# Transposed attention scores without the diagonal product: GpSimd zeroes the own key's exponentials

### Which function is being tuned?

```python
attn = jnp.einsum('bhnd,bhmd->bhnm', q, k) * SCALE
attn = attn * (1.0 - temperature[None] * eye)
attn = jax.nn.softmax(attn, axis=-1)
out = jnp.einsum('bhnm,bhmd->bhnd', attn, v)
```

### Which lines change?

The transposed score tiles lose their diagonal product; the score tiles for the maxima keep theirs. After the four exponentials of a step GpSimd writes zeros over the diagonal of the step's tiles with one select (up to 128 partitions by 4 x 128 elements). `weigh` waits for that select and runs in beats 2 and 3 of the next step. GpSimd's side work becomes a stream with a table of its own, and nearly all entries of the other tables move; the diff shows three of these tables in part.

```diff
-Z_TENSOR = [(0, "pv", []), (1, "oT2", ["oT2"]), (3, "aoT", ["aoT0", "aoT1"]), (5, "att0", ["att0"]),
-            (5, "att1", ["att1"]), (27, "x4T", ["x4T0", "x4T1"]), (37, "tree", ["tree"]), (43, "coefT", ["coefT"]),
-            (44, "out0", ["out0"]), (44, "out1", ["out1"])]
...
-Y2_TENSOR = [(0, "x2T", ["x2T0", "x2T1"]), (1, "route", ["route"]), (3, "hotT", ["hotT"]), (4, "hid0", ["hid0"]),
-             (4, "hid1", ["hid1"]), (4, "hid2", ["hid2"]), (4, "hid3", ["hid3"]), (5, "ffn0", ["ffn0"]),
-             (5, "ffn1", ["ffn1"]), (11, "x3T", ["x3T0", "x3T1"]), (13, "q0", ["q0"]), (13, "k0", ["k0"]),
...
+Z_TENSOR = [(2, "pv", []), (6, "oT2", ["oT2"]), (13, "aoT", ["aoT0", "aoT1"]), (15, "att0", ["att0"]),
+            (15, "att1", ["att1"]), (23, "x4T", ["x4T0", "x4T1"]), (25, "tree", ["tree"]), (38, "coefT", ["coefT"]),
+            (42, "out0", ["out0"]), (42, "out1", ["out1"])]
...
+Y2_TENSOR = [(5, "x2T", ["x2T0", "x2T1"]), (6, "route", ["route"]), (13, "hotT", ["hotT"]), (14, "hid0", ["hid0"]),
+             (14, "hid1", ["hid1"]), (14, "hid2", ["hid2"]), (14, "hid3", ["hid3"]), (15, "ffn0", ["ffn0"]),
+             (15, "ffn1", ["ffn1"]), (19, "x3T", ["x3T0", "x3T1"]), (21, "q0", ["q0"]), (21, "k0", ["k0"]),
...
+POOL_SIDE = [(5, "vc2"), (14, "zr"), (14, "r3"), (19, "er"), (57, "vc0"), (57, "du0"), (59, "du15"), (62, "du1"),
+              (62, "allr"), (62, "du2"), (66, "gate0"), (66, "vc1"), (66, "gate1"), (66, "gate2"), (69, "r2")]
...
+            def side(i, pv):
+
+                yield "vc2"
+                g.wait_ge(ao_ready, at(i, "ao_ready", 1))
+                g.sem_inc(waits_apart, 1)
+                copy_values(2)
+                yield "zr"
+                z_rstd(i)
+                yield "r3"
+                rstd(i + 1, 2, linked(y2_pool_links, "y2_pool_links", i + 1))
+                yield "er"
+                link = linked(y1_pool_links, "y1_pool_links", i + 2)
+                y1_head(i + 2, link)
+                yield "vc0"
+                next_values(BODY, i)
+                g.wait_ge(ao_ready, at(i, "ao_ready", 2))
+                g.sem_inc(waits_apart, 1)
+                copy_values(0)
+                yield from y1_rest(i + 2, pv, link, i)
+
+            def without_own(i, n, pv):
+
+                grp, j = divmod(n, NT)
+                w = width(j)
+                job = f"ST{GH * grp + GH - 1}_{j}"
+                g.wait_ge(pv.free(job), pv.freed(job))
+                g.sem_inc(waits_apart, 1)
+                own = PT[0:w, GH * (n % 2):GH * (n % 2) + GH, 128 * j:128 * j + w]
+                g.affine_select(out=own, in_=own, compare_op=ALU.not_equal, fill=0.0, base=0,
+                                pattern=[[0, GH], [-1, w]], channel_multiplier=1).then_inc(diag_zeroed, 1)
...
             with g.Fori(0, B) as i:
-                g.wait_ge(ao_ready, at(i, "ao_ready", 1))
-                g.sem_inc(waits_apart, 1)
-                copy_values(2)
-                z_rstd(i)
-                rstd(i + 1, 2, linked(y2_pool_links, "y2_pool_links", i + 1))
-                link = linked(y1_pool_links, "y1_pool_links", i + 2)
-                y1_head(i + 2, link)
-                next_values(BODY, i)
-                g.wait_ge(ao_ready, at(i, "ao_ready", 2))
-                g.sem_inc(waits_apart, 1)
-                copy_values(0)
-                y1_rest(i + 2, View(BODY, i), link, i)
+                pv = View(BODY, i)
+                beat = Beats(side(i, pv), POOL_SIDE)
+                for n in range(STEPS):
+                    beat(GH * n + GH)
+                    without_own(i, n, pv)
+                beat(BEATS + 1)
             z_rstd(B)
...
-                a.wait_ge(pv.free(job), pv.freed(job))
-                a.sem_inc(last_exp, 1)
                 beat(BEATS)
...
-                t.wait_ge(last_exp, at(n, "last_exp", AHEAD))
+                t.wait_ge(diag_zeroed, at(n, "diag_zeroed", AHEAD))
                 for c in range(2):
                     weigh(n, STEPS - 1, c)
...
-            def without_diagonal(pv, job, w, j, starts, n_rows, left, right):
+            def scores(pv, job, w, j, starts, n_rows, left, right, diagonal):
 
                 t.wait_ge(pv.free(job), pv.vacant(job))
                 for c, c0 in enumerate(starts):
-                    lo, hi = max(128 * j, c0), min(128 * j + w, c0 + CW)
+                    lo, hi = (max(128 * j, c0), min(128 * j + w, c0 + CW)) if diagonal else (0, 0)
                     ins = t.matmul(pv.slot(job)[0:w, c, 0:CW], lhsT=left[0:n_rows, 128 * j:128 * j + w],
                                    rhs=right[0:n_rows, c0:c0 + CW], start=True, stop=lo >= hi)
...
-                without_diagonal(pv, f"S{hd}_{j}", width(j), j, (0, T - CW), KD, Qs[:, hd, :], Ks[:, hd, :])
+                scores(pv, f"S{hd}_{j}", width(j), j, (0, T - CW), KD, Qs[:, hd, :], Ks[:, hd, :], True)
...
-                    without_diagonal(pv, f"ST{hd}_{j}", width(j), j, (0, CW), KD + 2, Ks[:, hd, :], Qs[:, hd, :])
+                    scores(pv, f"ST{hd}_{j}", width(j), j, (0, CW), KD + 2, Ks[:, hd, :], Qs[:, hd, :], False)
                     later, s = ahead(b)
                     maxima_product(s, i + later, pv)
-                    if n > 0 and hh == 1:
+                    if n > 0 and hh == 2:
                         if (n - 1) % NT == 0:
                             t.wait_ge(pv_taken, at(i, "pv_taken", (n - 1) // NT + 1))
                             t.sem_inc(waits_apart, 1)
-                        last_job = f"ST{GH * ((n - 1) // NT) + GH - 1}_{(n - 1) % NT}"
-                        t.wait_ge(pv.free(last_job), pv.freed(last_job))
+                        t.wait_ge(diag_zeroed, at(i, "diag_zeroed", n + AHEAD))
                         t.sem_inc(waits_apart, 1)
-                    if n > 0 and hh % 2 == 1:
-                        weigh(i, n - 1, hh // 2)
+                    if n > 0 and hh > 1:
+                        weigh(i, n - 1, hh - 2)
```

More of the change, by code:

```diff
@@ L84, in m_jobs @@
     return jobs
-Z_TENSOR = [(0, "pv", []), (1, "oT2", ["oT2"]), (3, "aoT", ["aoT0", "aoT1"]), (5, "att0", ["att0"]),
-            (5, "att1", ["att1"]), (27, "x4T", ["x4T0", "x4T1"]), (37, "tree", ["tree"]), (43, "coefT", ["coefT"]),
-            (44, "out0", ["out0"]), (44, "out1", ["out1"])]
-Z_SCALAR = [(3, "aoT"), (27, "x4T"), (38, "gelu"), (43, "coefT")]
-Z_VECTOR = [(0, "take"), (1, "heads_a"), (1, "heads_b"), (5, "att0"), (5, "att1"), (13, "ln4"), (37, "tree"),
-            (42, "coef"), (44, "out")]
@@ L102 @@
-VAL_TENSOR = [(48, "v0", ["v0"]), (50, "v1", ["v1"])]
-VAL_SCALAR = [(48, "v0"), (50, "v1")]
-Y1_TENSOR = [(13, "xnT", ["xnT0", "xnT1"]), (15, "xz0", ["xz0"]), (19, "xz1", ["xz1"]), (31, "xz2", ["xz2"]),
[3 rows of a table removed]
[L108 to L111, removed]
[5 rows of a table removed]
+Z_TENSOR = [(2, "pv", []), (6, "oT2", ["oT2"]), (13, "aoT", ["aoT0", "aoT1"]), (15, "att0", ["att0"]),
+            (15, "att1", ["att1"]), (23, "x4T", ["x4T0", "x4T1"]), (25, "tree", ["tree"]), (38, "coefT", ["coefT"]),
+            (42, "out0", ["out0"]), (42, "out1", ["out1"])]
@@ new lines @@
+Z_SCALAR = [(13, "aoT"), (23, "x4T"), (29, "gelu"), (38, "coefT")]
+Z_VECTOR = [(4, "take"), (6, "heads_a"), (6, "heads_b"), (15, "att0"), (15, "att1"), (20, "ln4"), (25, "tree"),
+            (31, "coef"), (42, "out")]
+Y2_TENSOR = [(5, "x2T", ["x2T0", "x2T1"]), (6, "route", ["route"]), (13, "hotT", ["hotT"]), (14, "hid0", ["hid0"]),
[3 rows of a table added]
+Y2_SCALAR = [(5, "x2T"), (7, "rexp"), (13, "hotT"), (14, "gelu0"), (14, "gelu1"), (14, "gelu2"), (14, "gelu3"),
+             (19, "x3T"), (21, "q0"), (21, "k0"), (22, "parts0"), (30, "q1"), (31, "k1"), (43, "parts1")]
@@ new lines @@
+Y2_VECTOR = [(6, "route"), (12, "hot"), (15, "res0"), (15, "res1"), (17, "ln3"), (21, "prod0"), (21, "restq0"),
+             (21, "restk0"), (22, "lastq0"), (22, "lastk0"), (42, "prod1"), (42, "restq1"), (42, "restk1"),
+             (43, "lastq1"), (45, "lastk1"), (57, "self")]
+VAL_TENSOR = [(47, "v0", ["v0"]), (58, "v1", ["v1"])]
+VAL_SCALAR = [(47, "v0"), (58, "v1")]
+Y1_TENSOR = [(21, "xnT", ["xnT0", "xnT1"]), (22, "xz0", ["xz0"]), (25, "xz1", ["xz1"]), (31, "xz2", ["xz2"]),
[3 rows of a table added]
+Y1_SCALAR = [(21, "xnT"), (22, "xi0"), (25, "xi1"), (31, "xi2"), (42, "u0"), (42, "u1"), (42, "u2"), (43, "prT"),
+             (46, "soft0"), (54, "soft1"), (56, "soft2"), (58, "Cs"), (58, "Bs"), (59, "decay0"), (59, "decay1"),
+             (61, "decay2"), (62, "e15"), (71, "tail")]
@@ L117 @@
+Y1_VECTOR = [(13, "stats"), (19, "xn"), (23, "conv0_0"), (23, "conv0_1"), (23, "conv0_2"), (25, "conv0_3"),
[5 rows of a table added]
 GATE_TENSOR = [(63, "xz3", ["xz3"]), (64, "xz4", ["xz4"]), (64, "xz5", ["xz5"])]
-GATE_SCALAR = [(63, "z0"), (64, "z1"), (64, "z2")]
-RES_VECTOR = [(43, "hn")]
+GATE_SCALAR = [(64, "z0"), (64, "z1"), (64, "z2")]
+RES_VECTOR = [(24, "hn")]
```

(36 more changed lines are left out.)

### What does the profiler show before the change?

The page is one execution under the profiler, slowest core; times in us unless marked ns, Lnnn a source line. Parts: engine busy times, 40 slices in busy tenths (PEclk is TensorE's granted clock), DMA queues, the critical chain, the costliest instruction groups (busy, mean ns, idle before and its releaser), DMA issues.

```text
span 8444.3 us, 128971 instructions
## 1 busy us (share of the span) xinstructions
PE 7410.8 (88%) x44631; PEld 4512.5 (53%) x44631; DVE 5668.8 (67%) x10828; ACT 3950.7 (47%) x5076; POOL 1129.1 (13%) x951
## 2 busy tenths in 40 slices
PE   6995788899888888888998888888889989888887
PEld 6994455555555555455555555555445555555554
DVE  1004577767777777777777777777777777777777
ACT  0001255555454555555555444555555554544554
POOL 2222111101111111111110111111111010111111
PEclk9886699989998898889989998898899998998998
DMA  3331111111111111111111111111111111111111
GB/s 85 90 91 30 30 37 28 36 34 37 31 30 37 29 32 37 37 37 28 34 37 37 28 33 37 27 34 37 37 31 34 34 37 35 30 33 37 27 34 36
DMA packets 259665, 316.89 MB, mean 38 GB/s; under 512 B 32657, under 2 KB 246906, under 8 KB 258852
## 3 DMA queue, kind: packets, MB, share of 16 engines
q1 hardware_dynamic: 258852, 306.76, 15.2%
HBM read 193.24 MB, written 131.91 MB: 39 GB/s over the span
## 4 chain that ended last, share of the span: by engine, by line
PE 55%; DVE 19%; issue 8%; ACT 8%; POOL 1%; DVEq 0%; DMA 0%; ACTq 0%; SPq 0%; PEld 0%; POOLq 0%; PEldq 0%
PE PS L1739 17%; PE PS L1982 12%; PE PS L1748 8%; PE PS L1927 7%; ACT big L1236 4%; DVE smax L1667 3%; DVE decays L1327 3%; PE PS L1762 2%; PE PS L1836 2%; PE PS L1985 2%; DVE decays L1326 1%; DVE gated L1335 1%; DVE gated L1334 1%; PE PS L1866 1%; PE PS L1906 1%
## 5 line engine op out<-in xcount | busy, mean ns | idle before, releaser
L1667 DVE TENSOR_REDUCE smax<-PS 128x1 f32<-128x732 f32 (+1 forms) x2338 | 2110.4, 913 | 1082.9 <-PE PS L1985 876.4
L1236 ACT ACTIVATE big<-PS 128x732 f32<-128x732 f32 (+1 forms) x2304 | 1784.9, 778 | 2248.4 <-PE PS L1985 1464.3
L1982 PE MATMUL PS<-big 96*128 96x366 bf16 (+3 forms) x9284 | 2324.0, 349 | 533.0 <-DVE smax L1667 318.5
L1982 PEld LDWEIGHTS PS<-big 96*128 96x128 bf16 (+3 forms) x9284 | 869.3, 110 | 1818.3 <-DVE smax L1667 529.9
L1985 PE MATMUL PS<-negbig,identb 128*128 128x128 bf16 (+4 forms) x5416 | 1201.3, 223 | 0.0
L1927 PE MATMUL PS<-big,V 128*17 128x366 f32 (+1 forms) x9248 | 1056.5, 536 | 97.2 <-issue 72.2
L1985 PEld LDWEIGHTS PS<-negbig,identb 128*128 128x128 bf16 (+1 forms) x5416 | 590.8, 109 | 199.6 <-issue 64.6
L972 POOL TENSOR_SCALAR V<-Vn 128x384 f32<-128x384 f32 x98 | 95.2, 972 | 3904.6 <-ACT Vn L1139 3494.7
L1739 PE MATMUL PS<-xTE,w_in 96*128 96x366 f32 x1632 | 558.0, 489 | 24.2 <-DVE x L1361 11.2
L1739 PEld LDWEIGHTS PS<-xTE,w_in 96*128 96x128 f32 x1632 | 314.5, 198 | 229.0 <-issue 22.0
L1739 PE MATMUL PS<-xTY,w 96*128 96x366 f32 x1056 | 404.9, 507 | 8.5 <-ACT hotT L1154 8.5
(11 more groups left out here) (264 smaller groups left out, 10854.3 us busy)
## 6 DMA issues: line engine op xcount, KB each, us to landing
big<-scr_qk SPq DMA_DIRECT2D x1188, 91.5 KB, 3.3
scr_qk<-decays SPq DMA_DIRECT2D x132, 411.8 KB, 3.4
big<-in_x SPq DMA_DIRECT2D x34, 588.0 KB
scr_h<-hY SPq DMA_DIRECT2D x33, 576.0 KB, 2.8
hX<-scr_h SPq DMA_DIRECT2D x32, 576.0 KB, 3.7
scr_emb<-scr_tok SPq DMA_DIRECT2D x32, 546.8 KB
inner<-scr_emb SPq DMA_DIRECT2D x34, 480.0 KB
out<-hX SPq DMA_DIRECT2D x33, 480.0 KB
```

The costliest lines, as they stand in the source:

```text
L1236: a.activation(halves(PT[0:w, GH * (n % 2) + hh, :]), pv.wide(job, w), ACT.Exp).then_inc(pv.free(job), 1)
L1667: v.tensor_reduce(smax[0:w, hd, j:j + 1], pv.wide(job, w), AX.XY, ALU.max).then_inc(pv.free(job), 1)
L1982: ins = t.matmul(pv.slot(job)[0:w, c, 0:CW], lhsT=left[0:n_rows, 128 * j:128 * j + w], rhs=right[0:n_rows, c0:c0 + CW], start=True, stop=l ...
```

### How long did it take before?

| quantity | value |
|---|---|
| median of three runs | 8436.73 us (8426.24 to 8443.29) |
| the profiled execution's own time | 8446.32 us |
| its span in the trace | 8444.3 us |
| TensorE matmul busy | 7410.8 us, 88% |
| TensorE weight load busy | 4512.5 us, 53% |
| VectorE busy | 5668.8 us, 67% |
| ScalarE busy | 3950.7 us, 47% |
| GpSimd busy | 1129.1 us, 13% |
| TensorE in the chain of waits | 55% |
| mean granted clock | 0.89 |

### What was expected?

TensorE, busiest at 88% of the span, was taken as the main bound. From 8437 us, 120 for the removed products and 70 for the moved tables were subtracted, giving about 8250 us, range 8080 to 8410.

### Did it help?

Slower: a run takes 2.7% more time than it did.

The changed kernel took 8668.71 us, median of four runs (8661.1 to 8671.0), beside 8440.01 us for the kernel before: a ratio of 1.0269, with a 95% interval of 1.0248 to 1.0289. It is slower by 229 us; the forecast was a gain of 190 us.

A forecast was written before the change was run, and what follows sets the result against it.

The forecast's parts named there:

- The moved tables gain 70 us: Beat tables: chains of the previous image's output and of the router get 15 beats instead of 5; 70 us, a guess.
- The weighted sums one beat later are off the path: Weighted sums of each step: one beat later, they give the select about two beats of cover, off the path in most steps.
- A removed product holds TensorE's stream for 0.04 to 0.06 us: Diagonal products of transposed score tiles: 2688 removed at 0.055 us each, 148 us if TensorE bounds every stretch.
- 80 to 150 us of that is gained: Same removed products: part is lost where a beat waits for ScalarE or VectorE, leaving 80 to 150 us, 120 in the middle.
- GpSimd's selects take 1.3 us each and lie off the path: After each step's last exponential: 576 selects, about 1.3 us each, 750 us in all, off the path in most steps.
- The rival: GpSimd's in-order stream: TensorE stands 10 us per image behind selects, 320 us added, about 8610 us; chance of slower 0.13.

### Why was the prediction wrong?

The forecast was 8250 us, by 120 us for the removed product and 70 us for the moved work; it came to 229 us slower.

**The main cause** is the moved tables. Put alone on the kernel before, with no line of the computing code changed, they cost 324 us (8769 us, ratio 1.0384, interval 1.0350 to 1.0418). They put late work of the Mamba block into beats 52 to 67 of the 72 beats of an image, and VectorE was already busy for nine tenths of that stretch. In the changed kernel VectorE's busy time there rose from 46.4 to 64.1 us per image and the stretch with it, from 51.8 to 72.1 us; the other beats gave back only 13.3 us (averages over 29 images). With the tables alone the stretch takes 72.0 us, with only their late rows 71.6 us (9019 us in all), and with the changed code in the tables of before 54.3 us. TensorE's own work in the stretch grew too, from 38.1 to 51.3 us, but it stands for 20.8 us of it, 7.1 us more than before.

In these tables the changed code does not lose: the tables alone took 97 us more than the whole change. With the product put back in the changed kernel it took 160 us more, with the weighted sums put back 146 us more, and without the select 8695 us against 8669, which is no clear difference.

Putting the tables back does not save the change, however. In the tables of before the changed code cost 268 us, by another path. There the weighted sums one beat later cost 193 us alone (8642 us, ratio 1.0229, interval 1.0212 to 1.0246), and the removed product alone cost 59 us. About a third of the sums' price lies in one place. In beats 36 and 37 ScalarE is busy 9.2 of 9.3 us, and the sum used to fill TensorE's time there for nothing. Moved to beat 38, it leaves TensorE standing for 2.37 us and then takes its 1.42 us in front of a projection; that beat grew from 2.8 to 5.0 us on average.

So each half of the change is slower on the kernel before, 324 and 268 us, and together they cost 227 us. The kernel before is a code and a layout that fit each other; the changed one is another such pair, and a worse one. No single part taken out of the change made it faster. Which rows of the tables would have to stand where stays open: with the late rows near their old beats, beats 52 to 67 took 53.8 us again, but beats 16 to 51 grew by 18 us, and the kernel took 8744 us.

Step by step:

- *The moved tables gain 70 us by giving the chains of the output and of the router more beats to hide in.* This is the step that failed worst, and it had no row behind it. The tables lost 324 us alone. The forecast looked at the rows that moved away from crowded beats and not at beats 52 to 67, where VectorE's rows went. Of the rows that it looked at it may have been right: the late rows alone cost 571 us, and with the early rows moved too the loss was 247 us less.
- *The weighted sums one beat later are off the path, with two beats of cover.* Wrong in the tables of before, where this move alone cost 193 us; in the moved tables it gained 146 us. Cover tells only when the sum's input is ready. What counted was which of TensorE's waits the sum used to fill.
- *A removed product holds TensorE's stream for 0.04 to 0.06 us, 148 us in all.* About right as busy time: TensorE's fell by 127 us with the product removed alone.
- *80 to 150 us of that is gained.* This failed as a term that can be added to others: in the kernel before the gain was -59 us, in the moved tables 160 us. Most of the difference lies in one beat, that of the Mamba block's output projection. TensorE stands there 1.9 us longer per image with the product removed alone, and 1.3 us longer with it put back in the changed kernel, so this beat counts against the removal in one layout and for it in the other. Without that beat the removed product gained 24 us in the kernel before and 73 us in the moved tables (from averages over 29 images).
- *GpSimd's selects take 1.3 us each and lie off the path.* Right as to the path, mis-sized in the price: the mean was 718 ns, 413.7 us in all against 750. TensorE waited 4.1 us for them, and without them the kernel took 8695 us.
- *The rival, 8610 us by TensorE standing 10 us per image behind selects.* Its time came close by luck, as its mechanism was not at work: 4.1 us in all. It did appear with the changed code in the tables of before, where TensorE waited 316 us for selects behind side work.

A part of VectorE's added time is a collision. Its own busy time rose by 197 us for the same 10828 instructions (5668.8 to 5865.3). The product of `delta` and `A` for the other states, first before, then after the change (ns, min/median/max):

```profile
L1345 DVE TENSOR_TENSOR xtY<-inner,Aneg x102: 506/525/2064, 761.8 to 8325.8; 128x360 f32<-128x360 f32 x102
```

```profile
L1378 DVE TENSOR_TENSOR xtY<-inner,Aneg x102: 506/837/2108, 757.2 to 8553.6; 128x360 f32<-128x360 f32 x102
```

Its median went from 525 to 837 ns, and its 102 instructions together from 56 to 120 us. In the trace all 102 now lie beside a pass of GpSimd, and 3 did before. The Trainium skill, page "SBUF — State Buffer", section "Who interferes with whom", says that a VectorE instruction with two inputs in SBUF contends with a GpSimd instruction that reads SBUF; the trace agrees, as the 99 that ran beside no pass before had a median of 525 ns, and the 102 that all run beside one after it 837 ns. The passes are those of GpSimd's side work: none of the 102 lies beside a select, and without the selects the median was still 838 ns. This is not the main cause: with the tables alone the median was 526 ns, and that kernel lost 324 us all the same.

### What carries over to other kernels?

Before moving work of the busiest engine to another beat "with enough cover", ask what that engine does in the beat it leaves: if another engine bounds that beat, the work was free there and will be paid for where it lands. In a tuned static schedule the parts of a change can't be priced one by one and summed; here the same removed product was worth -59 us in one layout and 160 us in the other. Look also at the beats that receive work, not only at those that lose it: a stretch that an engine already fills to nine tenths can grow by all that is added for that engine (here 17.7 us of VectorE's work and 20.3 us of length per image). Run each part alone on the old layout first, and compare busy time with span: busy time that falls while the span rises says that another engine or the order sets the end.

### What was not expected of the hardware?

- Removing 2688 matmuls made a kernel 59 us slower whose busiest engine they ran on. TensorE's wait in front of the Mamba block's output projection, which comes behind a branch, rose from 23.4 us (8 times) to 95.1 us (22 times), with nothing in the profile that released it. In the 19 of 29 images in which TensorE stood there for 1.6 us or more, it went on 3.1 to 3.6 us after the start of a packet of 16 KB in the queue that loads instructions; in the other ten that packet came at least 2.3 us before the beat, and TensorE stood for 0.7 us. The run without the product has 393 such packets instead of 424, about one fewer per image. No run changed the loading alone, so this stays a close match in time.
- The beat with the projection also ran at a lower clock with the product removed: on average 0.70 instead of 0.86, and in one image 0.68 instead of 0.96, with TensorE busy for 8.70 instead of 7.36 us with the same projection. The standing is not shown to be the reason. In that image the clock was at its lower level from before the standing, while TensorE was busy for about half of the time, and it rose to the upper one while the projection ran; and in the ten images in which TensorE stood for only 0.7 us it was 0.71 to 0.76. Over the image loop the mean clock was 0.90 in the kernel before and 0.88 in the changed one. The Trainium skill, page "TensorE: Matmul & The Clock Gate", section "What's actually happening", says that the lower level, 1.2 GHz, is the default and that activity releases it; the trace agrees in that, in that image, the clock rose only after the projection had begun.
- GpSimd's select over 128 x 512 elements took 718 ns on average (median 635 ns), so it is faster for each element than its pass over 384 elements, with a mean of 972 ns before.
